# New per-pair instruction orders, tile-wise normalising and piecewise late weights in a transformer block with conditioned normalisation

## The chip, the cores and the metric

One core of a Trainium2 chip runs the whole program. The metric is device time in microseconds (us). Three runs of the kernel before gave 543.42, 544.48 and 545.28 us, with a median of 544.48 us. One more run was profiled; it took 546.42 us, and its profile spans 544.3 us of that.

## What is computed

The reference is one transformer block over 4 images of 512 tokens and 256 channels, conditioned by one vector of 256 numbers for each image:

```
mod = silu(c) @ W_mod + b_mod                  # 6 vectors of 256 for each image
sh_msa, sc_msa, g_msa, sh_mlp, sc_mlp, g_mlp = split(mod, 6)
x = x + g_msa * attention(layernorm(x) * (1 + sc_msa) + sh_msa)
x = x + g_mlp * (gelu(z @ W1 + b1) @ W2 + b2)  # z = layernorm(x) * (1 + sc_mlp) + sh_mlp
```

The attention has 16 heads of width 64, so q, k and v are 1024 wide (W_qkv is 256 x 3072, W_out 1024 x 256), with a softmax over 512 keys. The MLP is 1024 wide. Everything is float32 in memory.

## The kernel before, in words

Each float32 factor of a product is split into a high and a low float16 part, and a product is made as three float16 products (high by high, high by low, low by high). So there are many small operations that split things: a cast to the high part, then a subtraction that leaves the low part.

**Pairs.** The attention runs over 32 pairs of heads (4 images x 8 pairs), numbered j = 0 to 31. A pair has four quarters of 128 query rows. A quarter's scores (line 1201, six matmuls) fill one of three PSUM buffers of 128 x 1024, in turn, so that the scores of a quarter can be made only when the quarter three before it has been read out for the last time. A quarter then goes through these steps: VectorE takes the row maxima (`row_max`, line 899), ScalarE makes the two exponentials with their sums (`exps`, line 649), VectorE the reciprocals (line 905), ScalarE the high half of the probabilities (`high_half`, line 658), VectorE the low half (`low_half`, line 910), which frees the buffer. SyncE's queue then turns both halves with DMA transposes (lines 346 to 366): eight for a pair, of which the first waits until the values of the pair two before are made.

**Side work of pair j.** While the scores of pair j are worked on, TensorE projects k and q of pair j+1 (`project`, line 1143) and a half of v (`project_v`, line 1151), all into one bank, `ps_proj`; it multiplies the probabilities of pair j-2 with v (`values(0)` to `values(3)`, line 1164). VectorE copies k and q out of the bank (`k_part`, `q_part`, lines 889 and 894), ScalarE copies v (`v_part`, line 675) and the head outputs of pair j-3 (`copy_outputs`, line 668), and GpSimd splits all four copies (`split_k`, `split_q`, `split_v`, `split_outputs`, lines 453 to 508), each a cast and a subtraction.

**What else lies in the pairs.** Pairs 4, 5 and 12 to 15 also turn and modulate one of two halves of the next images' normalised rows (`LN_PARTS`, line 274) through the same bank. GpSimd normalises the rows of images 1, 2 and 3 at the end of its lists of pairs 1, 10 and 12 (`normalise`, line 490, four tiles at once), and splits W_qkv in pairs 0 to 4 and W_out, W1 and W2 in twelve pieces (line 277). Pairs 16 to 31 each hold one of sixteen chunks of the output projection of images 0 and 1 (`early_out`, line 1288: twelve matmuls into `ps_proj`, read by ScalarE in `read_early`, line 681).

**Order.** There is no scheduler: each engine has its instruction list, written out by hand in its own `pair(j, m)` (GpSimd line 538, ScalarE 693, VectorE 921, TensorE 1216), and semaphores hold them together. For a pair with a chunk the lists before are:

- TensorE: score 0, score 1, k projection, score 2, chunk, values 0 and 1, q projection, score 3, values 2 and 3, v projection.
- VectorE: row_max 0, low half 3 of pair j-1, k_part, reciprocals 0, row_max 1, row_max 2, low half 0, reciprocals 1, q_part, reciprocals 2, row_max 3, low halves 1 and 2, reciprocals 3.
- ScalarE: exps 0, copy_outputs, high half 0, exps 1, read_early, exps 2, high halves 1 and 2, exps 3, v_part, high half 3.
- GpSimd: split k, split v, split q, split the head outputs, then the pair's weights or normalising.

**Start and end.** All loads are issued on SyncE's queue in one list (lines 320 to 344), the late weights W_out, W1 and W2 as three loads of 1 MB at its end; the first transposes come behind them. TensorE makes the modulation columns (line 1110) when the first part of W_mod is there, then turns the first image's normalised rows. After the pairs, the MLP of each image runs in turn (lines 1333 to 1367): eight hidden products with Gelu, the turning of the next image's normalised rows, then the second product. Meanwhile GpSimd adds gated biases to the residual rows (`add_attn_bias`, `add_mlp_bias`, lines 563 to 600).

## Time and profile before

| | before |
|---|---|
| median of 3 runs | 544.48 us |
| the profiled run, and its span | 546.42 us, 544.3 us |
| TensorE matmul busy | 482.3 us, 89% |
| VectorE busy | 457.7 us, 84% |
| ScalarE busy | 427.3 us, 78% |
| GpSimd busy | 351.2 us, 65% |
| mean granted TensorE clock | 0.986 of full speed |
| last chain, by engine | PE 34%, DVE 28%, ACT 12%, issue 11%, POOL 7%, DMA 4% |

PE is TensorE's matmul, PEld its weight load, DVE VectorE, ACT ScalarE, POOL GpSimd, SPq the queue of SyncE. L916 is line 916 of the kernel. A timeline row gives start, duration, engine, line, operation, output <- input by the program's names, shapes, the number of instructions merged, and in brackets the idle time of the engine before it and who ended it. The duration of a matmul reaches to its modelled end, while the next one starts earlier. A row of busy time by stage gives the stretch, its length, then the busy us (and instructions) of PE, PEld, DVE, ACT and POOL, then the granted TensorE clock, the mean busy share of the 16 DMA engines and GB/s. `r` in a row stands for one of several reused regions, and `gates` also for the low probabilities, which live in the same place.

### The profile page before, as it was taken

The numbers are of one execution on the slowest core, as the hardware profiler recorded it, in microseconds if no ns is written. First come the engines' busy times: TensorE is split into PE (matmuls) and PEld (weight loads), VectorE is DVE, ScalarE is ACT, GpSimd is POOL, SyncE is SP. The second block draws the span as 40 slices with busy tenths as digits, with TensorE's granted clock in tenths as the row PEclk, the third lists the DMA queues.
The fourth block names the chain that finished last, engine by engine and source line by source line (L and its number), as shares of the span: only waits on it lengthen the run. The fifth ranks groups of instructions, "written<-read, shape, count | busy, mean of one in ns | idle before, by whom it ended". The sixth has DMA issues, their size and how long they took to land.

```text
span 544.3 us, 10062 instructions
## 1 busy us (share of the span) xinstructions
PE 482.3 (89%) x3389; PEld 245.1 (45%) x3389; DVE 457.7 (84%) x803; ACT 427.3 (78%) x944; POOL 351.2 (65%) x410
## 2 busy tenths in 40 slices
PE   7967898888888899999989999999996999899997
PEld 6422333333333343433434444444443748386756
DVE  5889799999999979999999999899999777835642
ACT  2679799999999979999999999999999363713570
POOL 0889789966598987678788885756564614630300
PEclk9988899999999989999999999999999999999999
DMA  7999999998999989899899999999999930001001
GB/s 227 367 199 179 218 180 179 170 180 170 179 176 166 193 134 184 155 171 170 169 170 173 159 179 169 156 174 174 156 167 210 196 107 20 19 2 40 14 27 39
DMA packets 285570, 83.27 MB, mean 153 GB/s; under 512 B 273472, under 2 KB 283468, under 8 KB 285520
## 3 DMA queue, kind: packets, MB, share of 16 engines
q1 hardware_dynamic: 285520, 82.64, 80.5%
q8 instruction: 27, 0.44, 0.3%
q14 instruction: 23, 0.19, 0.1%
HBM read 13.39 MB, written 2.11 MB: 28 GB/s over the span
## 4 chain that ended last, share of the span: by engine, by line
PE 34%; DVE 28%; ACT 12%; issue 11%; POOL 7%; DMA 4%; SPq 3%; DVEq 0%; POOLq 0%; ACTq 0%
DVE gates L916 17%; ACT r L664 7%; PE ps_vals L1168 5%; PE ps_proj L1091 4%; PE ps_scores L1091 4%; PE ps_scores L1092 4%; PE ps_scores L1093 4%; PE ps_scores L1212 4%; PE ps_proj L1093 3%; PE ps_proj L1092 3%; ACT ps_scores L654 3%; DVE neg_max L902 3%; DMA r<-gates 2%; DMA r<-in_L_cond_W_qkv_dram 2%; DVE r L897 2%
## 5 line engine op out<-in xcount | busy, mean ns | idle before, releaser
L916 DVE SCALAR_TENSOR_TENSOR gates<-ps_scores,recip,r 128x512 f16<-128x512 f32 x256 | 176.8, 743 | 4.7 <-ACT r L664 4.7
L654 ACT ACTIVATE ps_scores<-ps_scores,neg_max 128x512 f32<-128x512 f32 x256 | 171.7, 679 | 7.6 <-DVE neg_max L902 7.6
L664 ACT ACTIVATE r<-ps_scores,recip 128x512 f16<-128x512 f32 x256 | 159.9, 707 | 20.4 <-DVE recip L908 20.1
L902 DVE TENSOR_REDUCE neg_max<-ps_scores 128x2 f32<-128x1024 f32 x128 | 152.4, 1212 | 10.2 <-PE ps_scores L1212 10.2
L1212 PE MATMUL ps_scores<-r 64*128 64x512 f16 x768 | 106.0, 385 | 42.1 <-DVE gates L916 39.1
L1168 PE MATMUL ps_vals<-r,v_hi 128*64 128x512 f16 x512 | 90.1, 391 | 7.7 <-POOL v_lo L451 5.6
L1212 PEld LDWEIGHTS ps_scores<-r 64*128 64x128 f16 x768 | 28.1, 95 | 109.7 <-DVE gates L916 75.4
L449 POOL CAST r<-r 128x512 f16<-128x512 f32 x62 | 37.9, 611 | 59.3 <-DVE r L892 41.0
L451 POOL TENSOR_TENSOR r<-r 128x512 f16<-128x512 f32 x62 | 71.7, 1157 | 5.0
L654 ACT ACTIVATION_READ_ACCUMULATOR ps_scores<-ps_scores,neg_max 128x1 f32 x256 | 57.5, 225 | 0.0
L1168 PEld LDWEIGHTS ps_vals<-r,v_hi 128*64 128x64 f16 x512 | 29.2, 110 | 50.0 <-issue 18.1
L1168 PE MATMUL ps_vals<-r,v_lo 128*64 128x512 f16 x256 | 49.8, 385 | 0.0
L1091 PE MATMUL ps_proj<-xnT_hi,wqkv 128*128 128x512 f16 x124 | 47.9, 386 | 0.0
L1092 PE MATMUL ps_proj<-xnT_lo,wqkv 128*128 128x512 f16 x124 | 47.2, 381 | 0.0
L1093 PE MATMUL ps_proj<-xnT_hi,wqkv 128*128 128x512 f16 x124 | 47.0, 379 | 0.0
L748 ACT ACTIVATE r<-ps_proj,b_col 128x512 f32<-128x512 f32 x16 | 11.0, 687 | 41.7 <-PE ps_proj L1093 39.7
L507 POOL TENSOR_TENSOR r<-r 128x512 f16<-128x512 f32 x32 | 37.3, 1167 | 2.6
L451 POOL TENSOR_TENSOR v_lo<-r,v_hi 128x512 f16<-128x512 f32 x32 | 37.0, 1156 | 2.6
L1091 PE MATMUL ps_proj<-wqkv,xnT_hi 128*128 128x256 f16 x128 | 36.1, 282 | 0.0
L1093 PE MATMUL ps_proj<-wqkv,xnT_lo 128*128 128x256 f16 x128 | 35.9, 280 | 0.0
L1092 PE MATMUL ps_proj<-wqkv,xnT_hi 128*128 128x256 f16 x128 | 35.8, 280 | 0.0
L1093 PE MATMUL ps_scores<-w_hi,r 128*128 128x256 f16 x128 | 34.9, 273 | 0.0
(157 smaller groups left out, 907.3 us busy)
## 6 DMA issues: line engine op xcount, KB each, us to landing
r<-in_L_cond_W_qkv_dram SPq DMA_DIRECT2D x2, 1152.0 KB, 10.1
r<-in_L_cond_W_dram SPq DMA_DIRECT2D x2, 1024.0 KB, 14.9
r<-r SPq DMA_TRANSPOSE x128, 3.4
r<-gates SPq DMA_TRANSPOSE x128, 3.4
out_dram<-wqkv SPq DMA_DIRECT2D x8, 256.0 KB, 2.1
r<-in_x_dram SPq DMA_DIRECT2D x3, 512.0 KB, 4.8
r<-in_L_cond_W_mod_dram SPq DMA_DIRECT2D x1, 1024.0 KB, 6.6
r<-in_L_cond_W_out_dram SPq DMA_DIRECT2D x1, 1024.0 KB, 14.5
```

Of the source, the lines that this page charges most:

```text
L449: nc.gpsimd.tensor_copy(hi, made).then_inc(hi_ready, 1)
L451: nc.gpsimd.tensor_tensor(lo, made, hi, ALU.subtract).then_inc(ready, 1)
L507: nc.gpsimd.tensor_tensor(o_lo_of[:, n, :], o_f32, o_hi_of[:, n, :], ALU.subtract).then_inc(o_lo_ready, 1)
L654: e = nc.scalar.activation(made[:, h, :], made[:, h, :], ACT.Exp, bias=neg_max[:, qt, h:h + 1], accum_out=sums[:, m % 2, qt, h:h + 1])
L664: ins = nc.scalar.activation(probs_hi[:, qt, h, :], ps_scores[slot(m, qt)][:, h, :], ACT.Copy, scale=recip[:, qt, h:h + 1])
L902: nc.vector.tensor_reduce(neg_max[:, qt, :], ps_scores[slot(m, qt)][:, :, :], AX.X, ALU.max, negate=True).then_inc(max_ready, 1)
L916: ins = nc.vector.scalar_tensor_tensor(out=probs_lo[:, qt, h, :], in0=ps_scores[slot(m, qt)][:, h, :], scalar=recip[:, qt, h:h + 1], in1=p ...
L1091: nc.tensor.matmul(out, w_hi, m_hi, start=first, stop=False)
L1092: nc.tensor.matmul(out, w_hi, m_lo, start=False, stop=False)
L1093: return nc.tensor.matmul(out, w_lo, m_hi, start=False, stop=last)
L1168: ins = nc.tensor.matmul(ps_vals[DH * h:DH * (h + 1), :], v[:, k, u, DH * h:DH * (h + 1)], p[:, u, h, k, :], start=(k == 0 and i == 0), st ...
L1212: ins = nc.tensor.matmul(ps_scores[slot(m, qt)][:, h, :], q[rows, u, qt * P:(qt + 1) * P], k[rows, u, :], start=(i == 0), stop=(i == 2))
```

## The change

It rewrites the four lists of a pair, the load list, where GpSimd normalises, and some steps of the start and the end:

- TensorE: score 0, k projection, score 1, then turning or chunk, score 2, values 0, q projection, values 1, score 3, v projection, values 2 and 3. In pair 32, one tile of the third image's output projection comes before the values.
- VectorE: k_part stands before low half 3 of pair j-1.
- ScalarE: modulating and read_early stand before high half 0, and v_part before exps 3.
- GpSimd: the cast of the head outputs stands between the cast and the subtraction of k, their subtraction behind the split of q. Normalising is by tiles, spread over pairs 1, 2 and 9 to 13; the halves of image 1 are modulated in pairs 5 and 6 instead of 4 and 5.
- Loads: the first part of W_mod is issued by ScalarE; W_qkv's last load is cut in two; the late weights come as twelve loads of 256 KB behind the transposes of pairs 4 to 19, the biases behind those of pair 5, the rows of images 2 and 3 behind those of pairs 1 and 2.
- Start: the high half of the first modulated rows is written straight from PSUM, and the first scores wait only for the first 128 columns of q's low half.
- End: GpSimd's bias work for the second image waits until the third image's rows are normalised.

```diff
@@ -265,16 +266,19 @@
...
-        LN_PARTS = {4: (1, 0), 5: (1, 1), 12: (2, 0), 13: (2, 1), 14: (3, 0), 15: (3, 1)}
-        NORMALISE = {1: 1, 10: 2, 12: 3}
+        LN_PARTS = {5: (1, 0), 6: (1, 1), 12: (2, 0), 13: (2, 1), 14: (3, 0), 15: (3, 1)}
+        NORMALISE = {1: ((1, 0), (1, 1)), 2: ((1, 2), (1, 3)), 9: ((2, 0),), 10: ((2, 1), (2, 2), (2, 3)),
+                     11: ((3, 0),), 12: ((3, 1), (3, 2)), 13: ((3, 3),)}
...
-        WREST = {5: 0, 6: 1, 11: 2, 13: 3, 16: 4, 17: 5, 18: 6, 19: 7, 20: 8, 21: 9, 22: 10, 23: 11}
+        WREST = {7: 0, 9: 1, 11: 2, 14: 3, 16: 4, 17: 5, 18: 6, 19: 7, 20: 8, 21: 9, 22: 10, 23: 11}
+        WREST_LOADS = {4: 0, 6: 1, 8: 2, 10: 3, 12: 4, 13: 5, 14: 6, 15: 7, 16: 8, 17: 9, 18: 10, 19: 11}
...
@@ -320,7 +329,6 @@
...
-            sp.dma_start(wmod_raw[:, :, 0:2 * D], wmod_dram[:, :, 0:2 * D]).then_inc(wmod_loaded[0], 16)
@@ -333,15 +341,29 @@
...
-            for c in range(DC):
-                sp.dma_start(wqkv_dst[:, c, :, 2 * P:], wqkv_dram[:, c, :, 2 * P:]).then_inc(wqkv_loaded[2], 16)
-            for i, (raw, w, n) in enumerate(((wout_raw, W_out, PAIRS), (w1_raw, W1, DC), (w2_raw, W2, FC))):
...
+            for i, cols in ((2, slice(2 * P, 4 * P)), (3, slice(4 * P, PAIRS * P))):
+                for c in range(DC):
+                    sp.dma_start(wqkv_dst[:, c, :, cols], wqkv_dram[:, c, :, cols]).then_inc(wqkv_loaded[i], 16)
+            def load_biases():
...
+            def load_wrest(n):
+                w, cols = ((W_out, D), (W1, MLP), (W2, D))[n // 4]
+                rows = PAIRS * D // 4 // cols
...
+                if rows:
+                    part = src[:, rows * (n % 4):rows * (n % 4 + 1), :]
+                else:
+                    c, half = n % 4 // 2, n % 2
+                    part = src[:, c:c + 1, half * (cols // 2):(half + 1) * (cols // 2)]
+                sp.dma_start(wrest_raw(n).rearrange("p (c n) -> p c n", c=max(rows, 1)), part).then_inc(wrest_loaded[n], 16)
@@ -377,8 +399,12 @@
...
-                    for b in range(2, B):
-                        sp.dma_start(x_of[b], x_tiles[:, b, :, :]).then_inc(x_loaded[b], 16)
+                if p in (1, 2):
+                    sp.dma_start(x_of[p + 1], x_tiles[:, p + 1, :, :]).then_inc(x_loaded[p + 1], 16)
+                if p == 5:
+                    load_biases()
+                if p in WREST_LOADS:
+                    load_wrest(WREST_LOADS[p])
@@ -427,12 +453,12 @@
...
-                pool.wait_ge(wrest_loaded[i], 16)
-                both_parts(raw[:, part], hi, lo, w, wrest_ready)
+                pool.wait_ge(wrest_loaded[n], 16)
+                both_parts(wrest_raw(n), hi, lo, w, wrest_ready)
...
@@ -454,7 +480,12 @@
...
-                split(k_hi[:, u, :], k_hi_ready, k_lo[:, u, :], k_ready, k_f32, n + 1)
+                nc.gpsimd.tensor_copy(k_hi[:, u, :], k_f32).then_inc(k_hi_ready, 1)
+            def split_k_lo(n, u):
+                pool.wait_ge(k_hi_ready, n + 1)
+                nc.gpsimd.tensor_tensor(k_lo[:, u, :], k_f32, k_hi[:, u, :], ALU.subtract).then_inc(k_ready, 1)
@@ -487,22 +518,25 @@
...
-            def normalise(b):
-                pool.wait_ge(newton_step, 12 * min(b, 2))
-                for t in range(QT):
+            def normalise(tiles):
+                for b, t in tiles:
...
-                    ins = nc.gpsimd.tensor_scalar(x_of[b][:, t, :], x_of[b][:, t, :], mv[:, n, 0:1], rstd[:, n:n + 1],
-                                                  ALU.subtract, ALU.mult)
-                ins.then_inc(xn_ready, 1)
-            def split_outputs(n, first):
+                    if t == 0:
+                        pool.wait_ge(newton_step, 12 * min(b, 2))
+                    nc.gpsimd.tensor_scalar(x_of[b][:, t, :], x_of[b][:, t, :], mv[:, n, 0:1], rstd[:, n:n + 1],
+                                            ALU.subtract, ALU.mult).then_inc(xn_ready, 1)
+            def split_outputs_hi(n, first):
...
+            def split_outputs_lo(n):
@@ -529,23 +563,31 @@
                                         ALU.subtract).then_inc(xnT_lo_ready, 1)
             pool.wait_ge(first_hi_ready[0], 1)
+            pool.wait_ge(first_mod1_ready[0], 1)
             nc.gpsimd.tensor_tensor(xnT_lo[:, 0, 0, :], mod1[:, 0, :], xnT_hi[:, 0, 0, :],
                                     ALU.subtract).then_inc(first_lo_ready[0], 1)
             wqkv_part(1)
             newton_steps(QT, 2 * QT, 0)
-            wqkv_part(2)
             def pair(j, m):
                 u = m % 2
                 early = isinstance(j, int) and j < FIRST
                 if exists(j, ahead=1):
                     split_k(j + 1, 1 - u)
+                if exists(j, back=3) and exists(j):
+                    split_outputs_hi(j - 3, early)
+                if exists(j, ahead=1):
+                    split_k_lo(j + 1, 1 - u)
+                if j == 0:
+                    wqkv_part(2)
                 if exists(j, back=1):
                     split_v(j - 1, 1 - u)
                 if exists(j, ahead=1):
                     split_q(j + 1, 1 - u)
                 if exists(j, back=3):
-                    split_outputs(j - 3, early)
+                    if not exists(j):
+                        split_outputs_hi(j - 3, early)
+                    split_outputs_lo(j - 3)
                 if j in LN_PARTS:
                     split_modulated(j)
                 n = early_chunk(j)
@@ -591,13 +633,13 @@
...
-            pool.wait_ge(mlp_made, 2)
+            pool.wait_ge(xn2_ready, 3)
...
-            for b in range(2, B):
-                pool.wait_ge(xn2_ready, b + 1)
-                add_mlp_bias(b)
+            add_mlp_bias(2)
+            pool.wait_ge(xn2_ready, 4)
+            add_mlp_bias(3)
@@ -607,6 +649,8 @@
...
+            wmod_dram = W_mod.rearrange("(c p) n -> p c n", p=P)
+            act.dma_start(wmod_raw[:, :, 0:2 * D], wmod_dram[:, :, 0:2 * D]).then_inc(wmod_loaded[0], 16)
@@ -616,9 +660,9 @@
...
-            def modulated(b, c, made):
-                return nc.scalar.activation(mod1[:, 0, :], made, ACT.Identity, bias=modT[:, c, b:b + 1],
+            def modulated(b, c, made, to):
+                return nc.scalar.activation(to, made, ACT.Identity, bias=modT[:, c, b:b + 1],
@@ -627,14 +671,13 @@
...
-                modulated(*LN_PARTS[j], ps_proj[:, :]).then_inc(mod1_ready, 1)
+                modulated(*LN_PARTS[j], ps_proj[:, :], mod1[:, 0, :]).then_inc(mod1_ready, 1)
...
-            modulated(0, 0, ps_turn[:, 0, :]).then_inc(first_mod1_ready[0], 1)
-            act.wait_ge(first_mod1_ready[0], 1)
-            nc.scalar.activation(xnT_hi[:, 0, 0, :], mod1[:, 0, :], ACT.Copy).then_inc(first_hi_ready[0], 1)
+            modulated(0, 0, ps_turn[:, 0, :], xnT_hi[:, 0, 0, :]).then_inc(first_hi_ready[0], 1)
+            modulated(0, 0, ps_turn[:, 0, :], mod1[:, 0, :]).then_inc(first_mod1_ready[0], 1)
@@ -701,21 +744,20 @@
                         act.wait_ge(early_ready, QT * EARLY_BATCHES)
                         modulate2(0, False)
                     copy_outputs(j - 3)
-                if exists(j):
-                    high_half(j, m, 0)
                 if early and j in LN_PARTS:
                     modulate(j)
                 if exists(j):
-                    exps(j, m, 1)
                     if early_chunk(j) is not None:
                         read_early(early_chunk(j))
+                    high_half(j, m, 0)
+                    exps(j, m, 1)
                     exps(j, m, 2)
                     high_half(j, m, 1)
                     high_half(j, m, 2)
+                    v_part(j)
                     exps(j, m, 3)
                     if j == NP - 1:
                         copy_outputs(j - 2)
-                    v_part(j)
                     high_half(j, m, 3)
                     if j == NP - 1:
                         act.wait_ge(b1_loaded, 16)
@@ -860,11 +902,12 @@
...
+                nc.vector.tensor_scalar(xnT_hi[:, 1, 0, :], ps_turn[:, 1, :], modT[:, DC + 1, 0:1], modT[:, 1, 0:1],
+                                        ALU.mult, ALU.add).then_inc(first_hi_ready[1], 1)
...
+                dve.wait_ge(first_hi_ready[1], 1)
...
-                nc.vector.tensor_copy(xnT_hi[:, 1, 0, :], mod1[:, 1, :]).then_inc(first_hi_ready[1], 1)
-                dve.wait_ge(first_hi_ready[1], 1)
@@ -883,7 +926,8 @@
...
-            first_low(ps_vals[:, :], 1 / WS, q_hi[:, 0, :], q_hi_ready, q_lo[:, 0, :], q_ready)
+            first_low(ps_vals[:, 0:P], 1 / WS, q_hi[:, 0, 0:P], q_hi_ready, q_lo[:, 0, 0:P], first_q_ready)
+            first_low(ps_vals[:, P:T], 1 / WS, q_hi[:, 0, P:T], q_hi_ready, q_lo[:, 0, P:T], q_ready)
@@ -922,10 +966,10 @@
                 early = isinstance(j, int) and j < FIRST
                 if exists(j):
                     row_max(j, m, 0)
+                if exists(j, ahead=1):
+                    k_part(j + 1)
                 if exists(j, back=1):
                     low_half(j - 1, m - 1, 3)
-                if exists(j, ahead=1):
-                    k_part(j + 1)
                 if exists(j):
                     reciprocals(j, m, 0)
                     row_max(j, m, 1)
@@ -1186,10 +1230,10 @@
...
+            pe.wait_ge(wqkv_first_lo_ready, 1)
+            first_project(first, 1, 0, 0, False, False)
...
-            pe.wait_ge(wqkv_first_lo_ready, 1)
-            first_project(first, 1, 0, 0, False, False)
@@ -1203,7 +1247,9 @@
...
-                    pe.wait_ge(q_ready, p + 1)
+                    pe.wait_ge(*((q_ready, p + 1) if exists(p, back=1) else (first_q_ready, 1)))
+                if p == 0 and qt == 1:
+                    pe.wait_ge(q_ready, 1)
@@ -1218,7 +1264,6 @@
                 early = isinstance(j, int) and j < FIRST
                 if exists(j):
                     score(j, m, 0)
-                    score(j, m, 1)
                 if exists(j, ahead=1):
                     if exists(j, back=1):
@@ -1232,8 +1277,15 @@
                         pe.wait_ge(xnT_lo_ready, DC * (B - 1) if j == FIRST - 1 else DC * (j // PAIRS + 1))
                     project(1, j + 1, k_made)
-                if j == NP - 1:
-                    pe.wait_ge(v_copied, j)
+                if exists(j):
+                    score(j, m, 1)
+                if early and j in LN_PARTS:
+                    b, c = LN_PARTS[j]
+                    pe.wait_ge(xn_ready, QT * b)
+                    pe.wait_ge(k_copied, j + 1)
+                    turn_layernorm(b, c, ps_proj[:, :])
+                if early_chunk(j) is not None:
+                    pe.wait_ge(*((k_copied, j + 1) if exists(j, ahead=1) else (v_copied, j)))
                     early_out(early_chunk(j))
                 if exists(j):
                     if j == 0:
@@ -1242,14 +1294,8 @@
                 if early and j == 0:
                     pe.wait_ge(q_ready, 1)
                     gate_products()
-                if early and j in LN_PARTS:
-                    b, c = LN_PARTS[j]
-                    pe.wait_ge(xn_ready, b)
-                    pe.wait_ge(k_copied, j + 1)
-                    turn_layernorm(b, c, ps_proj[:, :])
-                if early_chunk(j) is not None and j < NP - 1:
-                    pe.wait_ge(k_copied, j + 1)
-                    early_out(early_chunk(j))
+                if j == NP:
+                    attn_out(2, 0)
                 if j == NP + 1:
                     turn_layernorm2(0, False)
                     attn_out(2, QT - 1)
@@ -1263,7 +1309,6 @@
                     else:
                         pe.wait_ge(gates_read, 1)
                     values(0, u)
-                    values(1, u)
                 if exists(j, ahead=1):
                     if early and j in LN_PARTS:
                         pe.wait_ge(mod1_ready, ln_part(j) + 1)
@@ -1272,17 +1317,18 @@
                     else:
                         pe.wait_ge(k_copied, j + 1)
                     project(0, j + 1, q_made)
+                if exists(j, back=2):
+                    values(1, u)
                 if exists(j):
                     score(j, m, 3)
+                    pe.wait_ge(*((q_copied, j + 1) if exists(j, ahead=1) else (early_read, early_chunk(j) + 1)))
+                    project_v(j, u, v_made)
                 if exists(j, back=2):
                     pe.wait_ge(v_ready, j if exists(j) else NP)
                     values(2, u)
                     values(3, u)
-                if exists(j):
-                    pe.wait_ge(*((q_copied, j + 1) if exists(j, ahead=1) else (early_read, early_chunk(j) + 1)))
-                    project_v(j, u, v_made)
                 if j == NP:
-                    for tile in range(QT - 1):
+                    for tile in range(1, QT - 1):
                         attn_out(2, tile)
             def early_out(n):
```

## Rows read from the trace of the kernel before

**Rows 1.** Busy time by stage: an undisturbed pair, and one of the second half.

```profile
146.00:158.00 12.00, 10.43 (x75) 4.17 (x74) 11.59 (x19) 11.34 (x28) 8.22 (x10) 1.00 1.11 174
...
293.90:306.50 12.60, 11.64 (x86) 5.24 (x85) 11.55 (x19) 11.62 (x28) 11.10 (x14) 1.00 0.88 167
```

**Rows 2.** Timeline, VectorE: the first reduction of pairs 0, 2, 3, 11, 12, 16, 31.

```profile
19.76 1.22 DVE L902 TENSOR_REDUCE neg_max<-ps_scores 128x2 f32<-128x1024 f32 x1 [0.65 <-PE ps_scores L1212]
...
44.88 1.23 DVE L902 TENSOR_REDUCE neg_max<-ps_scores 128x2 f32<-128x1024 f32 x1 [0.21 <-PE ps_scores L1212]
...
60.23 1.22 DVE L902 TENSOR_REDUCE neg_max<-ps_scores 128x2 f32<-128x1024 f32 x1 [3.72 <-PE ps_scores L1212]
...
157.14 1.21 DVE L902 TENSOR_REDUCE neg_max<-ps_scores 128x2 f32<-128x1024 f32 x1
...
168.98 1.20 DVE L902 TENSOR_REDUCE neg_max<-ps_scores 128x2 f32<-128x1024 f32 x1
...
219.99 1.20 DVE L902 TENSOR_REDUCE neg_max<-ps_scores 128x2 f32<-128x1024 f32 x1
...
408.69 1.20 DVE L902 TENSOR_REDUCE neg_max<-ps_scores 128x2 f32<-128x1024 f32 x1
```

**Rows 3.** Timeline of a late pair, all engines: the round that closes on itself.

```profile
295.59 1.27 ACT L664 ACTIVATE r<-ps_scores,recip 128x512 f16<-128x512 f32 x2 [0.54 <-DVE recip L908]
...
296.89 1.41 DVE L916 SCALAR_TENSOR_TENSOR gates<-ps_scores,recip,r 128x512 f16<-128x512 f32 x2 [0.21 <-ACT r L664]
...
298.35 0.82 PE L1212 MATMUL ps_scores<-r 64*128 64x512 f16 x6 [0.59 <-DVE gates L916]
...
299.11 0.28 PE L1091 MATMUL ps_proj<-wout_hi,r 128*128 128x256 f16 x1
...
301.94 0.39 PE L1091 MATMUL ps_proj<-xnT_hi,wqkv 128*128 128x512 f16 x1
...
303.44 0.69 DVE L897 TENSOR_SCALAR r<-ps_proj 128x512 f32<-128x512 f32 x1 [0.84 <-PE ps_proj L1093]
...
304.20 1.23 DVE L902 TENSOR_REDUCE neg_max<-ps_scores 128x2 f32<-128x1024 f32 x1
...
305.34 2.72 DVE L916 SCALAR_TENSOR_TENSOR gates<-ps_scores,recip,r 128x512 f16<-128x512 f32 x4
```

**Rows 4.** Timeline of the same pair, ScalarE: its other operations.

```profile
296.74 0.66 ACT L654 ACTIVATE ps_scores<-ps_scores,neg_max 128x512 f32<-128x512 f32 x1
...
298.07 0.61 ACT L673 ACTIVATE r<-ps_vals 128x512 f32<-128x512 f32 x1
...
301.48 0.40 ACT L687 ACTIVATE attn_first<-ps_proj 128x256 f32<-128x256 f32 x1
...
307.03 0.60 ACT L679 ACTIVATE r<-ps_proj 128x512 f32<-128x512 f32 x1
```

**Rows 5.** Timeline, GpSimd and TensorE in pair 1 and pair 2.

```profile
46.42 4.86 POOL L495 TENSOR_SCALAR r<-r,mv,rstd 128x256 f32<-128x256 f32 x4
...
54.93 0.64 PE L1168 MATMUL ps_vals<-r,v_hi 128*64 128x512 f16 x2 [2.39 <-POOL v_lo L451]
```

**Rows 6.** Timeline of the start, SyncE's queue, VectorE, TensorE and ScalarE.

```profile
2.16 0.47 SPq L323 DMA_DIRECT2D r<-in_L_cond_W_mod_dram  x1
...
4.11 1.48 DVE L794 BATCH_NORM_STATS2 stats<-r 128x6 f32<-128x256 f32 x4 [0.70 <-DMA r<-in_x_dram]
...
7.43 3.54 PE L1110 MATMUL ps_proj<-silu_c,r 128*128 128x4 f32 x16 [1.69 <-DMA r<-in_L_cond_W_mod_dram]
...
13.49 0.63 ACT L637 ACTIVATE xnT_hi<-r 128x512 f16<-128x512 f32 x1
...
14.26 0.38 PE L1179 MATMUL ps_proj<-xnT_hi,wqkv 128*128 128x512 f16 x1 [0.41 <-ACT xnT_hi L637]
```

**Rows 7.** Busy time in the second and third image's first MLP stage.

```profile
461.81:475.22 13.41, 10.71 (x49) 4.34 (x46) 11.64 (x28) 9.47 (x15) 8.89 (x10) 1.00 0.06 20
...
497.27:507.88 10.61, 10.37 (x49) 4.51 (x46) 8.62 (x28) 9.05 (x15) 0.00 (x0) 1.00 0.07 25
```

26 lines of the change are left out of this document (15 added, 11 removed).

## The prediction

> **What bounds the kernel now.** I read the busy time by stage first, then where each pair begins, then the chain inside one late pair, then the stages that leave the pattern. In an undisturbed pair (second half of pair 10, first of 11) ScalarE is busy 11.59 of 12.00 us and VectorE 11.34, TensorE only 10.43, GpSimd 8.22; in a pair with a chunk TensorE, ScalarE and VectorE are each busy between 11.5 and 11.7 of 12.60, so none is full [rows 1]. Timing the pairs by VectorE's first reduction: pair 11 takes 168.98 - 157.14 = 11.84 us; pairs 0 and 1 take 25.12, pair 2 15.35, pairs 3 to 11 108.75, pairs 12 to 15 51.01, and from 219.99 to 408.69 there are 15 pairs of 12.58 each [rows 2]. The undisturbed pair is held by the engines' own work; the others lose time to waits, 0.74 in each late pair.
>
> The late round closes on itself [rows 3]. High half 3 of one pair starts at 295.59; 1.30 later its low half 3 starts, 1.46 later score 2 of the next pair, which reuses that buffer; 0.76 later the chunk, then values 0 and 1 and q's projection (301.94, so chunk and values take 2.83, about 1.41 for each of the two parts); 1.50 later VectorE copies q, 0.76 later row_max 3 (304.20), 1.14 later low halves 1 and 2, which with the reciprocals behind them take 2.83 to the next high half 3 at 308.17. The sum is the period, 12.58. So the end is set by order: row_max 3 stands behind q's copy, and this behind chunk and values that all wait for score 2.
>
> **Late pairs (16 to 30).** The new lists take the chunk away from behind score 2, to behind k's copy, and make q's projection wait for only one product of values. I then follow the other long chain, from row_max 0 on: row_max 0 1.14; k_part now right behind it, 0.69 (q_part's row) and a gap of 0.04; the chunk to read_early 1.50, as from q's projection to q_part [rows 3]. Then ScalarE in its order, by [rows 3] and [rows 4]: read_early 0.28 (0.40 less overlap with what follows), high half 1.15 (295.59 to 296.74), exps of a quarter 1.33 (296.74 to 298.07). Read_early 0.28, high half 0 1.15, exps 1 and 2 2.66, high halves 1 and 2 2.30, v_part 0.50 (0.60 less overlap), exps 3 with the step to its reciprocal 1.48, reciprocal 0.08, and row_max 0 of the next pair. Sum 1.14 + 0.73 + 1.50 + 0.28 + 1.15 + 2.66 + 2.30 + 0.50 + 1.48 + 0.08 = 11.82. Against 12.58 that is 0.76, times 15 pairs **11.4 us**. Exps 0 and the head outputs' copy, 1.33 + 0.5, lie beside k_part and chunk. Bounds: not below TensorE's own work, 4 scores of 0.75, chunk and three projections of 1.41, four values of 0.71, about 11.5 (another 4.8 us over the 15 pairs); not above 12.58 unless a new wait enters, which is the rivals' part.
>
> **Pair 2.** GpSimd's four tiles of normalising take 4.86 at the end of pair 1's list, ahead of all splits of pair 2, and the values in pair 2 wait 2.39 for v's low half [rows 5]. The change leaves two tiles there and puts two into pair 2's list. I take 15.35 to 11.7: **3.6 us**; bounds 0 (the stall is merely moved) and 15.35 - 11.5 = 3.9.
>
> **Pairs 12 to 15.** They exceed four undisturbed pairs by 51.01 - 47.36 = 3.65 for the same reason (image 3 is normalised whole in pair 12). With tiles spread over pairs 11 to 13 that goes, and 4 x 0.2 comes on top, because k's copy ahead of low half 3 lets a pair come down from 11.84 to ScalarE's own 11.6 [rows 1]. But the last tile of image 3 now ends pair 13's list, while its turning in pair 14 has moved forward, ahead of score 2: I charge 1.1, most of a tile's 1.2. 3.65 + 0.8 - 1.1 = **3.3 us**; bounds 0 and 4.4.
>
> **Pairs 3 to 11.** Nine times 0.2 as above, 1.8; less 1.1 in pair 7, whose projection of k for image 1 now needs halves that are modulated in pairs 5 and 6 instead of 4 and 5, with only one pair to spare; less 0.3 for added transfers: **0.4 us**. Nearest bound for both late halves: 0 to 2.39 each, the wait of pair 2.
>
> **Pairs 0 and 1.** wqkv_part(2) moves from ahead of k's split to behind it. 25.12 becomes 23.3, a little under two undisturbed pairs (23.68) since pairs 0 and 1 multiply no probabilities yet: **1.8 us**; bounds 0 and 25.12 - 2 x 11.5 = 2.1.
>
> **Start.** W_mod's first part is the fourth load of SyncE's queue, issued at 2.16, and the columns begin at 7.43 after TensorE idled 1.69 for it [rows 6]. From ScalarE's queue it can be issued three issues of 0.47 earlier. I let the columns begin at 6.3, because two more warm-up products stand ahead: 1.1. The high half written straight from PSUM removes the cast of 0.63, on whose end the first projection waits, and the first quarter of q's low half saves 0.2. Sum **1.9 us**; bounds 0 and 1.69 + 0.83 = 2.5.
>
> **End.** The second image's first MLP stage takes 13.41 us with GpSimd busy 8.89, the third's 10.61 with GpSimd idle; VectorE's same 28 instructions are busy 11.64 in the one and 8.62 in the other [rows 7]. The bias work now waits until that stretch is over; the 2.8 come back less 0.1 of it later: **2.7 us**; bounds 0 (it slows the next stage instead) and 2.8. In pair 32 the first tile of an output projection fills idle time, half of a 1.41 step: **0.6**; bounds 0 and 1.4.
>
> **At nothing.** Loads moved behind transposes: twelve pieces of 256 KB, two x loads, the biases. At the 174 GB/s of [rows 1] a piece is 1.5 us of all DMA engines; if each held its pair's transposes for that long, 18 us would be lost. I cost them at zero because values lag two pairs behind, and because pair 11 is at the undisturbed 11.84 while the late weights of before are still moving (DMA share 1.11) [rows 1, 2]. k's low half comes up to 1.3 later, for the head outputs' copy and cast ahead of it; it is needed only by score 0 of the next pair, some 5 us later. Without that cover the same 1.3 would enter every pair.
>
> **Sum.** 1.9 + 1.8 + 3.6 + 0.4 + 3.3 + 11.4 + 0.6 + 2.7 = 25.7. The profiled run took 546.42, which becomes 520.7; it stands 1.94 above the median 544.48, so the forecast is 518.8.
>
> **The rivals.**
> 1. *The start gains nothing.* x and W_mod then move at the same time, and x, whose statistics wait for it until 4.11 [rows 6], lands later by what W_mod gains; this also eats the 0.83 behind it. 518.8 + 1.9 = 520.7. For it: TensorE's idle 1.69 ends with a transfer, not an issue. Against it: x is only 0.5 MB and the chain from x has slack up to the columns. The Trainium skill, "DMA: Bandwidth & Descriptors", section "Issuing engines are not separate DMA queues", says that DMAs started by several engines interleave on the same 16 DMA engines, and that only issuing time is saved; by that rule this rival is right, and no row of this trace shows two queues side by side.
> 2. *GpSimd's lists bind in part.* Values 1 behind q's projection free v's region later and delay the splits by 0.4 in the eight pairs that also split weights (GpSimd busy 11.10 of 12.60 [rows 1]), and half of the two stalls of normalising (3.5 + 3.65) stays, since the tiles still stand ahead of the next splits. 8 x 0.4 + 3.5 = 6.7: 525.5.
> 3. *The late round doesn't open.* The new place of the chunk makes a chain as long as the old one (read_early, now ahead of high half 0, waits for it), and a late pair stays at 12.58. 518.8 + 11.4 = 530.2. For it: my 11.82 has ScalarE nearly without a pause. Against it: in the undisturbed pair it does have none.
> 4. *Slower: waits inside GpSimd's list.* The cast of the head outputs now stands in the middle of k's split, and waits for ScalarE's copy (up to 0.7) and for values 2 and 3, which have moved behind v's projection (1.41 + the copy's 0.5 = 1.9). In pairs with side work the list becomes 11.1 + 0.7 + 1.9 = 13.7: 1.1 more than 12.58 in pairs 16 to 23 (+9), and 1.41 more than the mean of 12.29 in pairs 3 to 15 (+18.4). Of the 25.7 it leaves 15.9: 27.4 - 15.9 = 11.5 slower, 556. It decides from about 1.5 us of waits inside the list on. Against it: GpSimd has 3 to 4 us free in pairs without side work [rows 1] and can catch up.
>
> **How the numbers follow.** Forecast 0.49, rival 1 0.12, rival 2 0.25, rival 3 0.08, rival 4 0.06. Low end: late pairs at 11.5 (4.8) and no loss in pairs 7 and 14 (2.2) give 511.8; I take 511. High end 530.5, which takes in rival 3 and leaves rival 4 out. 0.3% of the median is 1.6 us, about what a measurement can tell: all cases but rival 4 are faster by far more. Faster 0.93, same 0.01, slower 0.06.
>
> **What would show it.** Right: reductions of pairs 16 to 30 some 11.8 apart, pair 2 under 12, pairs 12 to 15 near 47.7, the columns before 6.5, the second image's MLP stage near 10.6. Rival 2: values waiting for v's halves in pairs 16 to 23, those pairs longer than 24 to 30. Rival 3: VectorE or TensorE idle in the late pair with ScalarE as releaser at read_early. Rival 4: GpSimd idle between k's cast and subtraction, score 0 waiting for k's low half. The forecast is wrong if late pairs stay above 12.3, or if transfers of the weight pieces push transposes behind the values that need them.

## The result and the profile after

The changed kernel takes 538.35 us (median of 4 runs, 536.24 to 539.83), against 544.88 before (4 runs, 543.42 to 546.72): a ratio of 0.9875, interval 0.983 to 0.9921. It is faster by 6.5 us where 25.7 were forecast, and it lies above the stated range. The profiled run took 538.22, its span is 536.4.

In the page of the changed kernel TensorE's share of the last chain is up by a point, VectorE's down from 28% to 20%, and DMA's has doubled to 8%; SyncE's queue has 4% after 3%:

```profile
span 536.4 us, 10079 instructions
...
PE 35%; DVE 20%; ACT 15%; POOL 9%; DMA 8%; issue 7%; SPq 4%; POOLq 0%; DVEq 0%; ACTq 0%
```

The pairs are timed as in [rows 2], by VectorE's first reductions. Timeline of the changed kernel, VectorE, pairs 0, 2, 3, 12, 16 and 31:

```profile
21.29 1.22 DVE L946 TENSOR_REDUCE neg_max<-ps_scores 128x2 f32<-128x1024 f32 x1 [0.45 <-PE ps_scores L1258]
...
45.33 1.20 DVE L946 TENSOR_REDUCE neg_max<-ps_scores 128x2 f32<-128x1024 f32 x1
...
56.91 1.20 DVE L946 TENSOR_REDUCE neg_max<-ps_scores 128x2 f32<-128x1024 f32 x1
...
174.25 1.23 DVE L946 TENSOR_REDUCE neg_max<-ps_scores 128x2 f32<-128x1024 f32 x1
...
223.40 1.20 DVE L946 TENSOR_REDUCE neg_max<-ps_scores 128x2 f32<-128x1024 f32 x1
...
403.86 1.20 DVE L946 TENSOR_REDUCE neg_max<-ps_scores 128x2 f32<-128x1024 f32 x1
```

The differences of these rows, beside the prediction's terms:

| us | before | forecast | after | miss |
|---|---|---|---|---|
| start to the first reduction | 19.76 | 17.9 | 21.29 | +3.4 |
| pairs 0 and 1 | 25.12 | 23.3 | 24.04 | +0.7 |
| pair 2 | 15.35 | 11.7 | 11.58 | -0.1 |
| pairs 3 to 11 | 108.75 | 108.35 | 117.34 | **+9.0** |
| pairs 12 to 15 | 51.01 | 47.7 | 49.15 | +1.4 |
| pairs 16 to 30 | 188.70 | 177.3 | 180.46 | +3.2 |
| pair 31 to the end | 135.6 | 132.3 | 132.5 | +0.2 |

Two terms failed outright, with the wrong sign: the start and pairs 3 to 11. They make 12.4 of the 17.8 us by which the profiled run's span missed the forecast. The others came, in part or whole.

**The late pair went as forecast.** Timeline of pair 29 of the changed kernel, from VectorE, TensorE and ScalarE:

```profile
379.94 1.20 DVE L946 TENSOR_REDUCE neg_max<-ps_scores 128x2 f32<-128x1024 f32 x1
381.06 0.68 DVE L936 TENSOR_SCALAR r<-ps_proj 128x512 f32<-128x512 f32 x1
...
391.71 0.17 DVE L952 RECIPROCAL recip<-sums 128x2 f32<-128x2 f32 x1
391.79 1.20 DVE L946 TENSOR_REDUCE neg_max<-ps_scores 128x2 f32<-128x1024 f32 x1
...
381.80 0.28 PE L1135 MATMUL ps_proj<-wout_hi,r 128*128 128x256 f16 x1 [0.18 <-DVE r L936]
...
383.32 0.38 ACT L730 ACTIVATE r<-ps_proj 128x256 f32<-128x256 f32 x1 [0.17 <-PE ps_proj L1137]
383.60 1.26 ACT L707 ACTIVATE r<-ps_scores,recip 128x512 f16<-128x512 f32 x2
384.74 0.67 ACT L697 ACTIVATE ps_scores<-ps_scores,neg_max 128x512 f32<-128x512 f32 x1
...
387.39 2.46 ACT L707 ACTIVATE r<-ps_scores,recip 128x512 f16<-128x512 f32 x4
389.67 0.67 ACT L722 ACTIVATE r<-ps_proj 128x512 f32<-128x512 f32 x1
390.14 0.74 ACT L697 ACTIVATE ps_scores<-ps_scores,neg_max 128x512 f32<-128x512 f32 x1
```

Read from row_max 0 at 379.94: k_part 1.12 later, chunk 0.74, read_early 1.52, high half 0 0.28, exps 1 and 2 1.14 and 2.65 with high halves 1 and 2 2.28 behind them, v_part, 0.47 to exps 3, 1.57 to the reciprocal, 0.08 to row_max 0. That is the forecast's chain, 11.85 for 11.82. What kept the 15 pairs from 177.3 is next to it: pairs 24, 28 and 30 take 12.07 and pair 26 12.28, and there TensorE's score 0 waits 0.30 for GpSimd's halves of q, so that k's projection and VectorE's copy of k come 0.2 later. GpSimd is late because in every second pair its split of v, which stands ahead of that of q, waits 2.17 for values 1, which the change put behind q's projection. That is the mechanism of rival 2:

```profile
363.19 0.61 POOL L475 CAST v_hi<-r 128x512 f16<-128x512 f32 x1 [2.17 <-PE ps_vals L1212]
...
366.93 0.82 PE L1258 MATMUL ps_scores<-r 64*128 64x512 f16 x6 [0.30 <-POOL r L477]
```

**The end** also came. The second image's first MLP stage, at the same distance from the image's normalising as in [rows 7] and without GpSimd's work (busy time by stage of the changed kernel):

```profile
456.60:467.20 10.60, 10.48 (x50) 4.57 (x47) 8.48 (x27) 8.92 (x15) 0.00 (x0) 1.00 0.07 25
```

### The profile page after: what moved, and what is told of

It is laid out like the page before. It is cut to its first block, busy times and chain, and to the rows that moved or that the text cites. A ratio compares the mean times of both kernels' runs of the same rounds, so it can differ in the third digit from the quotient of the medians.

```text
span 536.4 us, 10079 instructions
## 1 busy us (share of the span) xinstructions
PE 484.9 (90%) x3391; PEld 242.4 (45%) x3391; DVE 459.2 (86%) x804; ACT 426.0 (79%) x944; POOL 348.0 (65%) x410
## 3 DMA queue, kind: packets, MB, share of 16 engines
HBM read 13.39 MB, written 2.11 MB: 29 GB/s over the span
## 4 chain that ended last, share of the span: by engine, by line
PE 35%; DVE 20%; ACT 15%; POOL 9%; DMA 8%; issue 7%; SPq 4%; POOLq 0%; DVEq 0%; ACTq 0%
ACT r L707 7%; DVE gates L960 7%; ACT ps_scores L697 6%; PE ps_scores L1258 5%; DVE neg_max L946 5%; PE ps_proj L1135 5%; PE ps_vals L1212 5%; PE ps_proj L1137 4%; PE ps_proj L1136 4%; DMA r<-r 4%; PE ps_scores L1137 3%; PE ps_scores L1135 3%; PE ps_scores L1136 3%; SPq L371 3%; DMA r<-gates 3%
## 5 line engine op out<-in xcount | busy, mean ns | idle before, releaser
L707 ACT ACTIVATE r<-ps_scores,recip 128x512 f16<-128x512 f32 x256 | 160.1, 710 | 17.9 <-DVE recip L952 13.1
L1258 PE MATMUL ps_scores<-r 64*128 64x512 f16 x768 | 107.2, 385 | 32.3 <-DVE gates L960 26.9
L1212 PE MATMUL ps_vals<-r,v_hi 128*64 128x512 f16 x512 | 95.5, 393 | 0.6 <-DMA r<-gates 0.6
L697 ACT ACTIVATION_READ_ACCUMULATOR ps_scores<-ps_scores,neg_max 128x1 f32 x256 | 60.6, 237 | 0.0
L1212 PEld LDWEIGHTS ps_vals<-r,v_hi 128*64 128x64 f16 x512 | 29.1, 110 | 50.8 <-issue 31.2
L1135 PE MATMUL ps_proj<-xnT_hi,wqkv 128*128 128x512 f16 x124 | 48.7, 393 | 1.1 <-POOL xnT_lo L562 1.1
L1136 PE MATMUL ps_proj<-xnT_lo,wqkv 128*128 128x512 f16 x124 | 47.7, 384 | 0.0
L1137 PE MATMUL ps_proj<-xnT_hi,wqkv 128*128 128x512 f16 x124 | 47.5, 383 | 0.0
L475 POOL CAST v_hi<-r 128x512 f16<-128x512 f32 x32 | 19.6, 612 | 32.3 <-PE ps_vals L1212 32.3
L1135 PE MATMUL ps_proj<-wqkv,xnT_hi 128*128 128x256 f16 x128 | 35.2, 275 | 0.0
L1136 PE MATMUL ps_scores<-w_lo,r 128*128 128x256 f16 x128 | 34.9, 273 | 0.0
```

The costliest lines, as they stand in the source:

```text
L697: e = nc.scalar.activation(made[:, h, :], made[:, h, :], ACT.Exp, bias=neg_max[:, qt, h:h + 1], accum_out=sums[:, m % 2, qt, h:h + 1])
L707: ins = nc.scalar.activation(probs_hi[:, qt, h, :], ps_scores[slot(m, qt)][:, h, :], ACT.Copy, scale=recip[:, qt, h:h + 1])
L1135: nc.tensor.matmul(out, w_hi, m_hi, start=first, stop=False)
L1136: nc.tensor.matmul(out, w_hi, m_lo, start=False, stop=False)
L1137: return nc.tensor.matmul(out, w_lo, m_hi, start=False, stop=last)
L1212: ins = nc.tensor.matmul(ps_vals[DH * h:DH * (h + 1), :], v[:, k, u, DH * h:DH * (h + 1)], p[:, u, h, k, :], start=(k == 0 and i == 0), st ...
```

## Where the start lost

Timeline of the start of the changed kernel, from VectorE, TensorE and GpSimd:

```profile
6.01 0.75 DVE L836 BATCH_NORM_STATS2 stats<-r 128x6 f32<-128x256 f32 x2 [2.60 <-DMA r<-in_x_dram]
...
14.51 1.52 DVE L911 TENSOR_TENSOR xnT_lo<-r,xnT_hi 128x512 f16<-128x512 f32 x1
...
17.80 1.30 DVE L844 TENSOR_SCALAR var<-mv 128x4 f32<-128x4 f32 x1
...
19.21 0.68 DVE L925 SCALAR_TENSOR_TENSOR r<-ps_proj,r 128x512 f16<-128x512 f32 x1
...
5.96 3.41 PE L1154 MATMUL ps_proj<-silu_c,r 128*128 128x4 f32 x16
10.87 1.97 PE L1178 MATMUL ps_scores<-ident,r 128*128 128x128 f32 x8 [1.50 <-DVE r L875]
...
14.33 1.16 POOL L567 TENSOR_TENSOR xnT_lo<-r,xnT_hi 128x512 f16<-128x512 f32 x1 [12.86 <-ACT r L665]
...
17.44 1.64 POOL L440 TENSOR_TENSOR wqkv<-r,wqkv 128x768 f16<-128x768 f32 x1
```

The columns begin at 5.96 (6.3 forecast), but x's statistics at 6.01 instead of 4.11 [rows 6], and the turning, which stands behind the columns and needs x's normalised rows, at 10.87, where before it began at 10.84. Rival 1 was right. The Trainium skill's rule that it named ("DMA: Bandwidth & Descriptors", "Issuing engines are not separate DMA queues") agrees with these rows.

The 1.5 us beyond that are a matter of who starts first. VectorE's low half of the modulated rows starts 0.18 after GpSimd's, takes 1.52, and ends 0.54 after it; `var` takes 1.30 and ends with GpSimd's subtraction at 19.1. Before, VectorE was 0.07 ahead and GpSimd the one that was slowed:

```profile
14.13 0.69 DVE L868 TENSOR_TENSOR xnT_lo<-r,xnT_hi 128x512 f16<-128x512 f32 x1
...
14.20 1.64 POOL L532 TENSOR_TENSOR xnT_lo<-r,xnT_hi 128x512 f16<-128x512 f32 x1 [12.73 <-ACT xnT_hi L637]
```

By the Trainium skill, "SBUF — State Buffer", section "Who interferes with whom", a VectorE instruction with two SBUF inputs contends with a GpSimd instruction that reads SBUF for a port pair that one of them holds alone, and issue order decides who waits. The rows of the two subtractions agree; that sentence does not cover `var`, which reads one tile. VectorE's list goes on to k's low half, and that to score 0.

Two experiments bear on it. **wmod_on_sync** takes the load back:

```
-            act.dma_start(wmod_raw[:, :, 0:2 * D], wmod_dram[:, :, 0:2 * D]).then_inc(wmod_loaded[0], 16)
...
+            sp.dma_start(wmod_raw[:, :, 0:2 * D], wmod_dram[:, :, 0:2 * D]).then_inc(wmod_loaded[0], 16)
```

> The changed kernel with one edit: the first part of W_mod is again the fourth load of SyncE's queue. Theory S (shared transfers): x landed late because it moved beside W_mod, so VectorE's first statistics go from 6.0 back to about 4.1, the first reduction from 21.29 to 19.3 or less (before: 19.76, less the direct high half), the time falls by 1.5 to 2. Rival (VectorE's own list): the extra VectorE operations and their stretching hold the start; the first reduction stays above 20.5 and the time within 1 us.

Measured: 536.38 us, ratio 0.9822 (0.9796 to 0.9849); statistics at 3.83, first reduction at 19.29. That looks like theory S, but the row of the columns says otherwise:

```profile
7.23 1.92 PE L1153 MATMUL ps_proj<-silu_c,r 128*128 128x4 f32 x16 [0.91 <-DMA r<-in_L_cond_W_mod_dram]
```

The same 16 products took 3.54 before and 3.41 after. In **loads_behind_1** (below), with the same load on the same queue, they took 3.54 again and the first reduction came at 21.88. So what this profile gained it owes to faster columns; a gain by the load's queue alone is not shown.

**late_first_vector_cast** makes VectorE's half of the rows as before (and loads the late weights ahead of the transposes):

```
-                nc.vector.tensor_scalar(xnT_hi[:, 1, 0, :], ps_turn[:, 1, :], modT[:, DC + 1, 0:1], modT[:, 1, 0:1],
-                                        ALU.mult, ALU.add).then_inc(first_hi_ready[1], 1)
...
+                nc.vector.tensor_copy(xnT_hi[:, 1, 0, :], mod1[:, 1, :]).then_inc(first_hi_ready[1], 1)
```

> The kernel late_weights_first with one more edit: VectorE's half of the first modulated rows is again made in float32, cast to the high half and subtracted, as before (ScalarE's half stays written straight from PSUM). Theory P (order of VectorE and GpSimd): in the changed kernel VectorE's low half of these rows starts at 14.51, after GpSimd's at 14.33, and takes 1.52 instead of 0.69; that wait and its like behind it make the start late. With the cast VectorE starts its low half at about 14.1, ahead of GpSimd; it takes 0.7 again, k's low half starts at 17.5 to 18 instead of 19.2, the first reduction at about 20 instead of 21.3 to 21.6. Rival S (x late behind W_mod): the first reduction stays at 21 or more. Pairs 3 to 11 stay at 110 to 111; the time is 531.

Measured: 534.17 us, ratio 0.9783 (0.9734 to 0.9833). Its start, from VectorE and GpSimd:

```profile
14.07 0.69 DVE L909 TENSOR_TENSOR xnT_lo<-r,xnT_hi 128x512 f16<-128x512 f32 x1
...
16.52 0.70 DVE L843 TENSOR_SCALAR var<-mv 128x4 f32<-128x4 f32 x1
...
14.21 1.56 POOL L566 TENSOR_TENSOR xnT_lo<-r,xnT_hi 128x512 f16<-128x512 f32 x1 [12.74 <-ACT r L664]
```

Theory P held: 0.14 ahead instead of 0.18 behind, and the 0.83 and 0.60 are gone. The first reduction comes at 20.38, and it would be earlier but for TensorE: its first products of q and k are 0.43 apart instead of 0.22 for seven steps. In **old_order_to_15_vector_cast** (below) that holds for five steps and the first reduction comes at 19.65, in **old_order_x_biases** for three and it comes at 19.09. The other part of the expectation failed: pairs 3 to 11 took 116.0, not 110 to 111.

## Where pairs 3 to 11 lost

In the changed kernel ScalarE's high halves wait for transposes. From the timelines of SyncE's queue and ScalarE, pairs 3 and 4:

```profile
66.81 0.58 SPq L403 DMA_DIRECT2D r<-in_x_dram  x1
67.49 1.23 SPq L371 DMA_TRANSPOSE r<-r  x1
68.77 3.29 SPq L371 DMA_TRANSPOSE r<-gates  x1
...
73.53 1.27 ACT L707 ACTIVATE r<-ps_scores,recip 128x512 f16<-128x512 f32 x2 [1.20 <-DMA r<-r]
```

Eight transposes a pair, 1.37 apart, are 11 of a pair's 11.6 us. A load between them takes 0.7 of the queue. Behind the load of image 3's rows (512 KB) one transpose took 3.29 us instead of 1.33, behind that of the gates (256 KB) one took 2.29. The weight pieces (256 KB) of pairs 4 to 10 show no such thing: the first four transposes behind each took 1.23 to 1.36. One transpose in about twelve takes some 2 us in every kernel here, also before and without a load near it.

```profile
93.95 0.58 SPq L366 DMA_DIRECT2D r<-in_L_cond_W_out_dram  x1
...
95.91 1.36 SPq L371 DMA_TRANSPOSE r<-gates  x1
```

A buffer of probabilities must be turned before the next pair fills it, so a late queue stretches the pair. The first transpose of pair p waits for the values of pair p-2, and the new order makes these later: in undisturbed pairs it stands 10.6 us behind the pair's first reduction, and 9.1 before. So it is in pair 3, whose first reduction before was at 60.23 [rows 2]; here it was at 56.91, and the transpose at 67.49. In the kernel before:

```profile
69.34 1.23 SPq L349 DMA_TRANSPOSE r<-r  x1
```

Two theories follow. T: the loads put between the transposes cost the time. O: the new order takes the time that would cover them.

| kernel | start | 3 to 11 | 12 to 15 | 16 to 30 | median |
|---|---|---|---|---|---|
| before | 19.76 | 108.75 | 51.01 | 188.70 | 544.88 |
| changed | 21.29 | 117.34 | 49.15 | 180.46 | 538.35 |
| late_weights_first | 21.57 | 110.92 | 48.38 | 179.48 | 532.70 |
| before_with_pieces | 19.62 | 110.09 | 49.37 | 188.74 | 544.39 |
| half_pieces | 20.87 | 114.82 | 48.31 | 181.29 | 536.35 |
| old_v_place | 20.99 | 113.20 | 49.89 | 188.65 | 542.14 |
| loads_behind_1 | 21.88 | 123.61 | 48.36 | 179.40 | 542.80 |
| late_first_ln45 | 20.37 | 115.22 | 48.44 | 180.04 | 532.59 |
| old_order_to_15 | 20.61 | 113.96 | 48.34 | 181.19 | 533.26 |
| old_order_to_15_vector_cast | 19.65 | 113.25 | 48.33 | 182.35 | 532.38 |
| old_order_x_biases | 19.09 | 109.30 | 49.41 | 182.01 | 530.63 |
| new_order_x_biases | 19.53 | 117.13 | 48.36 | 180.67 | 535.75 |

(Stages are those of one profiled run each, in us; the medians are of 4 to 10 runs.)

**late_weights_first**: the late loads and biases ahead of the first transpose.

```
-                if p in WREST_LOADS:
-                    load_wrest(WREST_LOADS[p])
...
+            for n in range(12):
+                load_wrest(n)
             for p in range(NP):
```

> The changed kernel with the twelve late loads and the biases issued before the first transpose instead of behind those of pairs 4 to 19. Theory T (transfers in the queue): these loads push the transposes back, ScalarE's high halves wait for them, and that is the 9 us lost in pairs 3 to 11; those pairs fall from 117.3 to about 109 us and the time by some 8 to 530. Rival O (order): the products of values, and with them the first transpose of each pair, come later in the new lists, and the queue is late even without loads; pairs 3 to 11 stay above 114 and the time above 535.

Measured: 532.70 us (530.12 to 534.31), ratio 0.9758 (0.9723 to 0.9792). Pairs 3 to 11 fell to 110.92, as T has it; but this was its fastest run, and late_first_vector_cast, with the same loads, had 116.0. In both the loads were still moving when pair 0 began. In late_first_vector_cast pair 0 began 1.2 earlier and its first transpose 1.0 later (27.38 instead of 26.36), which is 7.0 instead of 4.8 behind the reduction, and the queue was late up to pair 8. So the loads were not settled as the cause.

**before_with_pieces**: the kernel before, with the load pieces and biases of the change behind the transposes.

> The kernel before with only the twelve late loads and the biases moved behind the transposes as in the change (and the four parts of GpSimd's splitting that need them moved as there). Theory T: pairs 3 to 11 rise from 108.75 to 114 or more, and the time to 550. Rival O: the old lists start the transposes of a pair 1.4 to 3 us earlier, which covers the loads; pairs 3 to 11 stay within 1.5 of 108.75. Pair 2 may gain up to 3 if the early loads of before had a part in its 15.35.

Measured: 544.39 us, ratio 0.9977 (0.9954 to 1.0001); pairs 3 to 11 110.09, 1.3 more than before. That is O: the old order covers the loads. The forecast's "at nothing" was right for the old lists and wrong for the new ones.

**half_pieces** loads half of each piece early, so that 128 KB instead of 256 stay between the transposes.

> The changed kernel with the first half of each late piece (128 KB) loaded before the first transpose; the twelve loads behind the transposes of pairs 4 to 19 stay, each with the other 128 KB. With all of it loaded first, pairs 3 to 11 took 110.9 instead of 117.3. Theory B (bytes): the transposes are slowed by what the loads move; half the bytes give back half, pairs 3 to 11 take about 114. Theory I (issue): the place taken in the queue by a load and the slow transpose behind it cost the same for any size; they stay at 116.5 or more.

Measured: 536.35 us, ratio 0.9826 (0.9803 to 0.9849); 114.82, so that 2.5 of the 6.4 came back, the sum that theory B forecast. But the gain is not where the halved pieces are. It lies in pairs 5 and 7 (12.57 for 13.81, 13.62 for 14.85), and pair 5 waits for the transposes of pair 4, which all stand ahead of the first piece in the queue. Pairs 8 to 11 took 50.8, against 50.6 in the changed kernel and 46.9 in late_weights_first: there half of the bytes gave nothing back, as theory I has it. So B is not shown. An estimate of the issues alone, from the rows of SyncE's queue: four pieces of 0.68 and the biases' 2.06 are 4.8 us of the queue in pairs 4 to 10.

**values_before_v** and **old_v_place** put values 2 and 3 ahead of v's projection again, the second with v's copy behind exps 3 as before:

```
+                if exists(j, back=2):
+                    values(2, u)
+                    values(3, u)
                 if exists(j):
                     project_v(j, u, v_made)
```

> The changed kernel with values 2 and 3 again ahead of v's projection. Rival O: the first transpose of a pair in pairs 3 to 11 moves from 11.5 to about 10 us after the pair's first reduction, and those pairs fall from 117.3 to 112 or less, the time by 5. Theory T: they stay within 2 of 117.3, since the loads are still between the transposes. In the late pairs v's copy then comes 1.4 later; if it is on the chain there, they go from 12.0 to 12.3 or more, 5 us worse.

> The changed kernel with values 2 and 3 ahead of v's projection again and v_part behind exps 3 again, as before, so that v's later projection holds nobody up. Theory T with O (the loads cost time because the later values took the cover away): the first transpose of pairs 3 to 11 moves from 11.5 to about 10 us after the pair's first reduction with the loads still in place, and those pairs fall from 117.3 to 111 to 113. If the loads alone did it, they stay above 116. Late pairs 24 to 30 (84.05) change by less than 2 by my chain, since v_part costs ScalarE the same on either side of exps 3.

Measured: 580.95 us and 542.14, ratios 1.0651 (1.0598 to 1.0704) and 0.9938 (0.9916 to 0.996). The first was no test of O: ScalarE's v_part stands ahead of exps 3, so v's later projection entered every pair (13.3 on average in pairs 24 to 30), worse than the 12.3 allowed for. The second shows the queue 1.1 earlier (pair 2's first transpose 9.4 behind the reduction, not 10.6) and pairs 3 to 11 at 113.20, near what T with O has, and as much as the whole old order gets with these loads (113.96, below). But pairs 24 to 30 lost 3.6, where under 2 was expected, and all the late pairs together took 188.65, as before: the place of v that opens the late pairs is also the one that puts the queue 1.1 later in the early ones.

**loads_behind_1** moves the twelve loads and biases behind pair 1, where the queue has 5 us without work (and W_mod back to SyncE).

> The changed kernel with W_mod's first part on SyncE's queue and all twelve late loads and the biases behind the transposes of pair 1, where the queue has about 5 us without work before pair 2's. Both theories so far: start 19.3, pairs 0 and 1 23 to 24, pairs 3 to 11 about 111, the whole about 530. If 12 issues in a row push pair 2's transposes back for good, pairs 2 and 3 grow by 3 or more and the time stays above 533.

Measured: 542.80 us, ratio 0.994 (0.9907 to 0.9973). The last case came: pair 3 took 20.1, and the queue then stayed late to pair 8. **loads_behind_1_ln45**, which also loads image 3's rows there and modulates image 1's halves in pairs 4 and 5, was expected to be 2 to 3 us faster than that; it gave 537.21 to 547.66 us, ratio 0.9879 (0.9828 to 0.993), with pair 3 at 23.4 in its profile, and decides nothing more. **late_first_ln45** (late loads first, VectorE's cast, image 3's rows behind pair 1, image 1's halves in pairs 4 and 5) gave 532.59, ratio 0.9759 (0.9735 to 0.9784), and did not tell its two edits apart: against late_first_vector_cast pair 4 fell from 14.44 to 12.59, but pair 3 rose from 12.52 to 14.17 and pair 7 from 13.04 to 14.56.

> The kernel late_first_vector_cast with image 1's halves modulated in pairs 4 and 5 again and image 3's rows loaded behind pair 1 beside image 2's. If the halves came too late for pair 7, that pair falls from 13.2 to 12.2 or less; if the load behind pair 2 made pair 4 wait for transposes, pair 4 falls from 13.5 to 12.6, although it now holds a modulated half. Together 2 less: 529. If the 1 MB behind pair 1 makes the same trouble one pair earlier, pairs 3 and 4 together stay at 25.8 or rise.

**old_order_to_15** gives the four engines the lists of before in pairs 3 to 15 and keeps all else of the change.

> The changed kernel with the four engines' lists of pairs 3 to 15 in the order of before; loads, tiles of normalising, image 1's pairs, start and late pairs as changed. Theory O (the new order takes the spare time of the transposes' queue, the loads only use it up): the first transpose of pairs 3 to 11 moves from 11.5 to 9.5 to 10.5 us after the first reduction, pairs 3 to 11 fall from 117.3 to 109 to 111, pairs 12 to 15 stay near 49, the time falls by 7 to about 531. Theory T alone (loads behind the transposes, whatever the order): pairs 3 to 11 stay above 114, the time above 535.

Measured: 533.26 us, ratio 0.9794 (0.9744 to 0.9843); 113.96. Less than T allows, more than O does: pairs 5 (14.69) and 7 (13.97) remained. With VectorE's cast (**old_order_to_15_vector_cast**) the start added up as expected, 19.65, and pairs 3 to 11 stayed at 113.25; 532.38 us, ratio 0.9776 (0.9756 to 0.9797).

> The same with VectorE's half of the first modulated rows cast as before. If start and early pairs are separate causes, the first reduction comes at about 20 instead of 21.3, pairs 3 to 11 stay at 109 to 111, and the time is 1 less than without the cast, about 530. If the earlier start makes the queue late again, as in late_first_vector_cast, pairs 3 to 11 go back to 114 or more.

**old_order_x_biases** then loads image 3's rows behind pair 1 beside image 2's, and the biases behind pair 9; **new_order_x_biases** has the same loads with the new order everywhere. The two differ in the order of pairs 3 to 15 alone.

> The kernel old_order_to_15_vector_cast with image 3's rows loaded behind pair 1 beside image 2's, where the queue is idle for some 5 us, and the biases behind pair 9 instead of 5. If these transfers made the transposes late that pair 5 waits for, pair 5 falls from 14.6 to 12.5 and the time by about 2, to 530.5; if they only move the lateness, pairs 3 and 4 grow by as much as pair 5 falls (as pair 3 did, 14.17, with the late loads first).

> The kernel old_order_x_biases with the new order in pairs 3 to 15 too, that is the changed kernel with VectorE's cast of the start, image 3's rows loaded behind pair 1 and the biases behind pair 9. If the place of these two loads made the loss and the order none, pairs 3 to 11 take 105 to 108 (nine pairs of 11.6 to 12.0) and the time is 528 or less, the best so far. If the new order leaves the queue too little spare time for the weight pieces, pairs 6, 8 and 10 and those behind them stay above 12.5, pairs 3 to 11 above 112, and the time at 533 or more.

Measured: 530.63 us (529.60 to 532.29), ratio 0.9741 (0.9714 to 0.9767), against 535.75 (534.00 to 536.56), ratio 0.9815 (0.9784 to 0.9847); pairs 3 to 11 109.30 against 117.13. Pair 5 fell to 12.43, and pair 7 to 12.76 though image 1's halves stayed in pairs 5 and 6. **old_order_x_biases_ln45** moved these back to 4 and 5 and left pair 7 at 12.77 (531.13 us, ratio 0.9738, 0.971 to 0.9765): in this order the move costs nothing.

> The same with image 1's halves in pairs 4 and 5 again. If pair 7 waits for these halves, it falls from about 14.1 to 12.5 and the time by 1.5 more, to 529; pairs 3 to 11 then stand near the 108.75 of before. If pair 7 waits for late transposes instead, it stays above 13.3.

The place where the two orders part, in SyncE's queue, ScalarE and VectorE; first the old order:

```profile
63.83 1.28 SPq L371 DMA_TRANSPOSE r<-r  x1
...
75.85 0.58 SPq L398 DMA_DIRECT2D gates_first<-gate_store  x1
76.53 1.23 SPq L371 DMA_TRANSPOSE r<-r  x1
77.81 2.26 SPq L371 DMA_TRANSPOSE r<-gates  x1
...
81.73 1.27 ACT L709 ACTIVATE r<-ps_scores,recip 128x512 f16<-128x512 f32 x2
```

and the new order:

```profile
65.02 1.23 SPq L371 DMA_TRANSPOSE r<-r  x1
...
76.91 0.58 SPq L398 DMA_DIRECT2D gates_first<-gate_store  x1
77.59 1.23 SPq L371 DMA_TRANSPOSE r<-r  x1
78.86 3.00 SPq L371 DMA_TRANSPOSE r<-gates  x1
...
83.09 1.26 ACT L708 ACTIVATE r<-ps_scores,recip 128x512 f16<-128x512 f32 x2 [0.33 <-DMA r<-r]
...
91.67 1.41 DVE L960 SCALAR_TENSOR_TENSOR gates<-ps_scores,recip,r 128x512 f16<-128x512 f32 x2 [2.00 <-DMA r<-gates]
```

Both orders had pair 3's first reduction at 53.85 and 54.44, and have the same load of gates (256 KB). With the old order pair 3's transposes begin 9.98 behind the reduction, and high half 0 of pair 5 finds its buffer turned. With the new order they begin 10.58 behind it; that high half waits 0.33 and a low half of pair 5 2.00, pair 5 takes 14.80, and a piece follows every second pair before the queue has caught up. In all of pairs 3 to 11 ScalarE and VectorE wait nine times for transposes in the new order's trace, 6.2 us together, and not once in the old order's. With loads between the transposes the order is thus worth 7.8 us in these pairs of the two profiled runs, and 5.1 us in the medians.

## The other terms, tested

**whole_normalise_old_tail**: three whole images normalised again in pairs 1, 10 and 12, and GpSimd's bias work at the end as before.

> The changed kernel with GpSimd normalising images 1, 2 and 3 whole in pairs 1, 10 and 12 again, and its bias work at the end released as before. As in the prediction: pair 2 goes from 11.57 to 15 or more, pairs 12 to 15 from 49.1 to 51 or more (unless image 3's last tile in pair 13 costs more in pair 14 than the stall did), the second image's first MLP stage from about 10.6 to 13.4, and the stretch from pair 31 on from 132.6 to 135. In all 7 to 9 slower, 546. If the new lists alone had removed the stalls, pair 2 stays below 12.5.

Measured: 541.94 us, ratio 0.9938 (0.9913 to 0.9963). Pair 31 to the end took 135.57, 3.0 more: the tail's 2.7 is shown. Pair 2 went to 13.03 only, not 15, and pairs 12 to 15 stayed at 49.01. So tiles brought 1.5 of pair 2's 3.8 us and nothing in pairs 12 to 15. The late weights' loads had no part in pair 2, which took 15.63 in before_with_pieces. In pairs 12 to 15 that kernel took 49.37, 1.64 less than before, all of it in pair 13 (13.39 for 15.04), with the loads moved and GpSimd's split of one weight piece moved out of pair 13; which of these did it, and how much the lists did, no run separates.

**k_part_after_low**: k's copy behind low half 3 again, in VectorE's list only.

> The changed kernel with VectorE's copy of k behind low half 3 of the pair before again. By the chain that I followed (row_max 0, k's copy, chunk, read_early, high half 0 and so on), 1.32 enters every late pair: pairs 24 to 30 go from 84.05 to about 92, a late pair to 13.1, the whole to 545 or more. If another chain held the late pairs (TensorE's own 11.5, GpSimd's list), they stay below 86.

Measured: 563.50 us, ratio 1.0329 (1.0305 to 1.0353); every pair from 24 to 30 takes 13.47, 94.32 in all. The chain of the forecast holds the late pairs. In TensorE's timeline the chunk waits for that copy:

```profile
419.94 0.28 PE L1135 MATMUL ps_proj<-wout_hi,r 128*128 128x256 f16 x1 [1.44 <-DVE r L936]
```

## Why the prediction was wrong

- *Start (1.9, was -1.5).* W_mod's 1.1 fell to rival 1, which I had at 0.12. The 0.63 for the high half was there on TensorE (first projection at 13.70, before 14.26) and went back with more on VectorE: the step counted a cast removed and not that VectorE's subtraction now starts behind GpSimd's.
- *"At nothing" (0.3, was about 9).* The step that failed is the cover of the loads. I argued it from the old lists ("values lag two pairs behind"), though the change moves values 2 and 3 behind v's projection, and with them the start of each pair's transposes, from 9.1 to 10.6 us behind the first reduction. With the same loads, pairs 3 to 11 took 109.30 in the old order and 117.13 in the new. My other reason was a misreading: in pair 11 of before, from 157 us on, no late weights were moving. They had been issued by 20 us and, by the page, landed some 15 us after issue; the DMA share of 1.11 was the transposes'. I had even bounded the loads at 18 us, and left that out of the range. Transposes pushed back by the pieces were named as a sign of being wrong, and came, but they held up ScalarE's and VectorE's halves, not the values.
- *Pair 7 (1.1).* The wait came, 1.09 on TensorE at 108.57, but only 0.16 of it reached VectorE's copy of k, so the step took a wait for a delay. Pair 7 took 14.85 for two other reasons: 1.1 of waits for transposes, and 1.0 that I did not have. VectorE's `rstd` of images 2 and 3, ahead of pair 8's first reduction, starts 0.02 behind GpSimd's low part of the first weight piece, which the change put there from pair 5. The row of before and that of the changed kernel:

```profile
121.86 0.17 DVE L819 TENSOR_SCALAR rstd<-var 128x8 int32<-128x8 int32 x1
...
122.56 1.16 DVE L861 TENSOR_SCALAR rstd<-var 128x8 int32<-128x8 int32 x1
```

- *Pairs 0 and 1 (1.8, was 1.1).* With a granted clock of 1.00 in pair 0 the two took 23.05 (wmod_on_sync), under the forecast's 23.3. In the changed kernel's profile the grant was 0.50 (1.2 of 2.4 GHz) from 21 to 24 us, behind a TensorE that had idled 1.43 before score 0, and pair 0 took 12.53 instead of 11.54.
- *Pairs 12 to 15 (3.3, was 1.9).* The late queue reaches into pair 15 (12.74, and 11.95 with the loads first), and pair 14 takes 12.47 where 11.96 is a pair without a late tile: 0.5 of the 1.1 charged. With the loads first these pairs took 48.38.
- *Late pairs (11.4, was 8.2).* The chain was right to 0.03; GpSimd's 0.2 in every second pair, which rival 2 had named, and late transposes in pairs 17 and 21 (12.57 and 12.45) were not in it.
- *Pair 2, end.* Sizes right; for pair 2 the cause was mostly another than the tiles.

Of the rivals, 1 was right about W_mod's load; 2 named the wait for v's region that came (0.2 in every second pair, not 0.4 in eight), while the stalls that it kept did not; 3 and 4 did not come. The one that decided, the transposes' queue, was not among them: in pairs 3 to 15 of before no engine's idle time ends with a DMA. One sign was there. Two transposes of that stretch stand on the chain that ended last, at 113.55 and 137.81; the first row is

```profile
113.55 4.28 DMA r<-gates
```

## What to carry to other kernels

A queue that is busy 11 of 11.7 us is a bottleneck in waiting, even where no row waits for it: before reordering an engine's list, find what the queue's first transfer of a round waits for, and whether that moves. Loads cost nothing only under the order in which they were seen to cost nothing. And where two engines want the same port, taking work from the front of one list can hand the port to the other.

The best kernel here keeps the old order up to pair 15, the new one behind it, VectorE's cast at the start and image 3's rows behind pair 1: 530.63 us, 0.974 of the kernel before; old_order_x_biases_ln45, at 531.13, is no different.

## Not expected of the hardware

- A transpose kept SyncE's queue for 1.34 us, one in about twelve for some 2 us in every kernel. One behind a load of 512 KB took 3.29, one behind the gates' 256 KB 2.29; of the first four behind each weight piece of 256 KB in pairs 4 to 10 none took over 1.36.
- VectorE's subtraction of 128x512 took 0.69 or 1.52, GpSimd's 1.16 or 1.64, by which of the two had started 0.07 to 0.18 earlier.
- The 16 column products of the start took 3.41 to 3.54 us in before, after and loads_behind_1, and 1.89 to 1.92 in wmod_on_sync, late_first_vector_cast and late_first_ln45, all at a granted clock of 1.00 when they began. In wmod_on_sync the grant then fell to 0.50 (1.2 of 2.4 GHz), behind products without a pause since 7.23. Its busy time by stage:

```profile
8.00:10.00 2.00, 2.00 (x19) 2.00 (x19) 1.79 (x8) 0.84 (x1) 0.00 (x0) 0.91 0.98 307
10.00:12.00 2.00, 2.00 (x9) 1.44 (x8) 2.00 (x3) 1.45 (x2) 0.12 (x1) 0.50 1.09 321
```
